# An attention and feed-forward layer whose two phases become one instruction block, with earlier weight turns and masks built in two parts

**Profile.** How to read it: one execution, slowest core, us unless ns; L and a number is a source line. 1 busy time by engine, 2 the same in 40 slices (tenths; PEclk the granted TensorE clock), 3 DMA queues, 4 the chain that set the end, 5 groups by cost and what they waited for, 6 DMA issues and landing times. The chain is left out here.

```text
span 788.8 us, 22751 instructions
## 1 busy us (share of the span) xinstructions
PE 718.7 (91%) x8759; PEld 496.6 (63%) x8800; DVE 628.0 (80%) x1425; ACT 533.9 (68%) x886; POOL 444.3 (56%) x456
## 2 busy tenths in 40 slices
PE   1899999999899988989838999999999999999996
PEld 1788888888888877878813444444444444444443
DVE  2566888888978899798685888888888888888886
ACT  2354656657666675666576777777777777777775
POOL 6276777777867778777752444444444444444442
PEclk9899999979989997999858999999999999999999
DMA  5122223321323320221000000000000000000001
GB/s 176 42 81 81 91 91 96 96 67 59 95 69 96 96 88 23 69 69 56 2 0 1 15 27 23 18 29 27 25 18 28 27 27 15 28 28 28 14 28 41
DMA packets 20987, 39.27 MB, mean 50 GB/s; under 512 B 2320, under 2 KB 2448, under 8 KB 20880
## 3 DMA queue, kind: packets, MB, share of 16 engines
q1 hardware_dynamic: 20880, 37.82, 14.8%
HBM read 29.43 MB, written 8.39 MB: 48 GB/s over the span
## 5 line engine op out<-in xcount | busy, mean ns | idle before, releaser
L957 POOL TENSOR_TENSOR fz<-inter,finv 128x512 fp8e4<-128x512 f32 x128 | 151.6, 1185 | 213.6 <-DVE finv L1006 213.6
L939 ACT ACTIVATE fzb<-fz 128x512 bf16<-128x512 fp8e4 x128 | 144.2, 1126 | 0.0
L428 PE MATMUL o_ps<-vals,pT 128*128 128x33 f32 x1024 | 132.0, 286 | 2.9 <-issue 2.8
L428 PEld LDWEIGHTS o_ps<-vals,pT 128*128 128x128 f32 x1024 | 128.5, 204 | 7.6 <-issue 3.9
L971 DVE TENSOR_TENSOR inter<-sg,u_ps 128x512 f32<-128x512 f32 x128 | 88.0, 688 | 56.3 <-ACT sg L926 50.3
L895 PE MATMUL g_ps<-gateT,hT 128*128 128x512 bf16 x497 | 130.0, 381 | 2.3 <-PEq L165 1.3
L913 PE MATMUL y_ps<-downT,iT 128*128 128x512 bf16 x499 | 130.9, 382 | 0.8 <-issue 0.2
L895 PE MATMUL u_ps<-upT,hT 128*128 128x512 bf16 x499 | 130.1, 380 | 0.7
L946 ACT ACTIVATE iT<-t_ps 128x512 bf16<-128x512 bf16 x128 | 76.4, 597 | 77.9 <-PE t_ps L903 77.9
L686 DVE TENSOR_REDUCE nmax<-s_ps 128x8 f32<-128x1024 f32 x64 | 75.3, 1218 | 28.3 <-PE s_ps L381 28.3
L646 POOL TENSOR_TENSOR wy<-wM,wy 128x512 f32<-128x512 bf16 x48 | 54.6, 1166 | 73.0 <-DVE wM L806 73.0
(11 more groups left out here) (89 smaller groups left out, 1222.3 us busy)
## 6 DMA issues: line engine op xcount, KB each, us to landing
x<-x_dram SPq DMA_DIRECT2D x32, 256.0 KB, 2.7
ctx<-ctx_dram SPq DMA_DIRECT2D x32, 256.0 KB, 2.9
out_dram<-y SPq DMA_DIRECT2D x32, 256.0 KB, 2.0
wraw<-w_gate_dram SPq DMA_DIRECT2D x16, 256.0 KB, 3.4
wraw<-w_up_dram SPq DMA_DIRECT2D x16, 256.0 KB, 3.7
wraw<-w_down_dram SPq DMA_DIRECT2D x16, 256.0 KB, 4.4
ident<-identity_dram SPq DMA_DIRECT2D x1, 64.0 KB, 1.9
```

The costliest lines, as they stand in the source:

```text
L428: mm = nc.tensor.matmul(outputs[:, head // HO, head % HO, :], pT[:, (n * 2 + half) % HALVES, r, g, :], vals[:, u, head, :], start=True, st ...
L939: nc.scalar.activation(blocks_last(zb[:, s, :]), z8[:, c % 3, :].rearrange("p (b j) -> p j b", b=NB), ACT.Copy).then_inc(zb_ready, 1)
L957: nc.gpsimd.tensor_tensor(z8[:, c % 3, :].rearrange("p (b j) -> p b j", b=NB), inter[:, s, :].rearrange("p (b j) -> p b j", b=NB), inv[:, ...
```

**Old kernel.**

| what | value |
| --- | --- |
| time, median of 3 runs | 786.43 us (786.24 to 787.48) |
| profiled execution, its own time | 790.77 us |
| span of the profiled execution | 788.8 us |
| PE busy | 718.7 us, 91% |
| DVE busy | 628.0 us, 80% |
| ACT busy | 533.9 us, 68% |
| POOL busy | 444.3 us, 56% |

**Reference program.**

```python
def _mx_linear(x, w):
    return jnp.einsum('bsh,oh->bso', _q_act(x), _q_w(w))   # both rounded in blocks of 32
...
x = x + _L0_xattn_ref(_layernorm(x, axis=-1), ctx_2048, ctx_2048)   # softmax(q k / sqrt(32), causal) v
# feed-forward on h = _layernorm(x):
gate = _mx_linear(h, w_gate)          # 512 -> 2048
up = _mx_linear(h, w_up)              # 512 -> 2048
inter = jax.nn.silu(gate) * up
x = x + _mx_linear(inter, w_down)     # 2048 -> 512
```

**Patch.** Both phases stand in one block. Chunks begin at step 38, four to each step, behind the attention stages of that step in each engine's list. The feed-forward buffers lie on attention buffers that are free by then (sg, inter and y on pT; the rounded rows on qT and kT; the products in the banks of the scores). Up to chunk 40 the chunks are turned in one PSUM bank, from then on in two in turn. Weights are loaded two steps earlier, and their three turns stand at lag 7, spread over TensorE's list; two small operations on the weights' factors go from DVE to POOL. Half of the masks are built before the statistics are waited for, the third mask is a scaled copy made on ACT, and TensorE waits for the masks before the first scores and no longer before its first transpose.

```diff
-W_LOAD = 4
-W_MAXIMA = 6
-W_FACTORS = 6
-W_NORM = 6
-W_POWERS = 7
-W_ROUND = 7
-W_BACK2 = 8
-W_CLAMP = 8
-W_TURN0 = 8
-W_TURN1 = 9
-W_TURN2 = 9
+W_LOAD = 2
+W_MAXIMA = 4
+W_FACTORS = 4
+W_NORM = 4
+W_POWERS = 5
+W_ROUND = 5
+W_BACK2 = 6
+W_CLAMP = 6
+W_TURN0 = 7
+W_TURN1 = 7
+W_TURN2 = 7
...
-CONSTS = 20
+CONSTS = 15
...
+CHUNK_STEP = 38
+CHUNK_LAGS = 7
+PER_STEP = 4
+TAIL = (TILES + TURN_H - CHUNK_STEP) * PER_STEP
...
+def steps(stages, chunk_stages):
+    for step in range(CHUNK_STEP + ceil((CHUNKS + CHUNK_LAGS) / PER_STEP)):
         for lag, stage in stages:
             if 0 <= step - lag < TILES:
                 stage(step - lag)
+        first = (step - CHUNK_STEP) * PER_STEP
+        for chunk in range(first, first + PER_STEP):
+            for lag, stage in chunk_stages:
+                if 0 <= chunk - lag < CHUNKS:
+                    stage(chunk - lag)
...
+        rows_pT = pT[:, :, :, :, :].rearrange("p a b g c -> p (a b g c)")
+        sg, inter, y = (rows_pT[:, i * 2 * D:(i + 1) * 2 * D].rearrange("p (s d) -> p s d", d=D)
+                        for i in range(3))
...
+        g_ps, u_ps, y_ps = banks[:, 0:2, :], banks[:, 2:4, :], o_ps
+        t_ps = (turn[:, :].bitcast(BF16), turn16)
...
+        def t_bank(c):
+            return c % 2 if c > TAIL else 0
...
         def _(pe):
             pe.wait_ge(identb_ready, 3)
-            pe.wait_ge(consts_ready, CONSTS)
-            pe.wait_ge(picks_ready, 1)
...
             def scores(n):
                 u = n % 2
+                if n == 0:
+                    pe.wait_ge(consts_ready, CONSTS)
+                    pe.wait_ge(picks_ready, 2)
...
+            def products(c):
+                tile, m, s = c // CH, c % CH, c % 2
+                cols = slice(m * D, (m + 1) * D)
+                if c == 0:
+                    pe.wait_ge(tw_free, TILES // 2 * KINDS)
+                    pe.wait_ge(exp_done, TILES * 2)
+                if m == 0:
+                    pe.wait_ge(th_free, tile + 1)
+                wait(pe, inter_ready, c - 1)
...
+            def turn_chunk(c):
+                pe.wait_ge(iq_ready, c + 1)
+                wait(pe, iT_ready, c if t_bank(c - 1) == t_bank(c) else c - 1)
...
-            steps([(SCORE, scores), at(W_TURN1, turn_weights, 1), (TURN_Q, turn_q), at(WEIGH, weigh, 0),
-                   at(W_TURN2, turn_weights, 2), (TURN_K, turn_k), (SCORE, turned_scores),
-                   (SCORE, turn_maxima), (SCORE, mask_turned), (SCORE, subtract_maxima),
-                   at(WEIGH, weigh, 1), at(W_TURN0, turn_weights, 0), (TURN_H, turn_hidden)])
+            steps([(SCORE, scores), at(W_TURN0, turn_weights, 0), (TURN_Q, turn_q), at(WEIGH, weigh, 0),
+                   at(W_TURN1, turn_weights, 1), (TURN_K, turn_k), (SCORE, turned_scores),
+                   at(W_TURN2, turn_weights, 2), (SCORE, turn_maxima), (SCORE, mask_turned),
+                   (SCORE, subtract_maxima), (TURN_H, turn_hidden), at(WEIGH, weigh, 1)],
+                  [(0, products), (5, turn_chunk), (6, down)])
...
+            def scale_mask(n):
+                if n > 0:
+                    return
+                act.wait_ge(consts_ready, CONSTS)
+                nc.scalar.activation(masked_t, future_t, ACT.Copy, scale=MASKED / 100 / -ABSORB
+                                     ).then_inc(picks_ready, 1)
...
-            steps([(HIDDEN, hidden), at(W_TURN1, copy_weights, 1), (TURN_Q, copy_q),
-                   (NORMALISE, normalise), at(W_TURN2, copy_weights, 2), (TURN_K, copy_k),
-                   (WIDEN_H, widen), (COPY_VALS, copy_values), (SCORE, copy_maxima), (SCORE, exponentials),
-                   at(W_TURN0, copy_weights, 0), (TURN_H, copy_hidden)])
+            steps([(HIDDEN, hidden), at(W_TURN0, copy_weights, 0), (TURN_Q, copy_q),
+                   (NORMALISE, normalise), at(W_TURN1, copy_weights, 1), (TURN_K, copy_k),
+                   (WIDEN_H, widen), (TURN_K, scale_mask), (SCORE, copy_maxima), at(W_TURN2, copy_weights, 2),
+                   (SCORE, exponentials), (TURN_H, copy_hidden), (COPY_VALS, copy_values)],
+                  [(1, silu), (5, copy_chunk), (3, widen_chunk), (2, factor)])
...
+            def more_masks(n):
                 if n > 0:
                     return
                 pool.wait_ge(shift_ready, 1)
+                build_masks(2)
+                build_masks(3)
                 pool.wait_ge(consts_ready, CONSTS)
+
+            pool.wait_ge(consts_ready, 7)
+            build_masks(0)
+            build_masks(1)
+            pool.wait_ge(consts_ready, 11)
```

More of the change, by code:

```diff
@@ L25 @@
 from contextlib import ExitStack
+from math import ceil
 import numpy as np
@@ L135, in build @@
         identb = sb("identb", [P, P], BF16)
[L137 to L146, removed]
+        layers(nc, tensors, x_rows, ctx_rows, out_rows, w_gate, w_up, w_down, identity,
+               x1, hT, gateT, upT, downT, ident, identb)
+def steps(stages, chunk_stages):
+    for step in range(CHUNK_STEP + ceil((CHUNKS + CHUNK_LAGS) / PER_STEP)):
         for lag, stage in stages:
@@ L279, in attention_phase @@
         wq_ready = sem("wq_ready")
+        gate_ready = sem("gate_ready")
+        up_ready = sem("up_ready")
+        silu_ready = sem("silu_ready")
+        inter_ready = sem("inter_ready")
+        famax_ready = sem("famax_ready")
+        fpowr_ready = sem("fpowr_ready")
+        finv_ready = sem("finv_ready")
+        ffac_ready = sem("ffac_ready")
+        fz_ready = sem("fz_ready")
+        fzb_ready = sem("fzb_ready")
+        fzb_clamped = sem("fzb_clamped")
+        iq_ready = sem("iq_ready")
+        t_ready = sem("t_ready")
+        iT_ready = sem("iT_ready")
+        down_done = sem("down_done")
+        y_free = sem("y_free")
+        out_done = [sem(f"out_done{u}") for u in range(2)]
         TURN_ORDER = ((0, W_TURN0), (1, W_TURN1), (2, W_TURN2))
@@ L336, in _, with store @@
             load_ctx(1)
-            steps([(0, load_next_x), (LOAD_CTX, load_next_ctx), (W_LOAD, load_weights)])
+            def store(c):
+                tile, u = c // CH, c // CH % 2
+                if c % CH != CH - 1:
+                    return
+                sp.wait_ge(y_free, tile + 1)
+                sp.dma_start(out_rows[tile * P:(tile + 1) * P, :], y[:, u, :]
+                             ).then_inc(out_done[u], 16)
+            steps([(0, load_next_x), (LOAD_CTX, load_next_ctx), (W_LOAD, load_weights)],
+                  [(0, store)])
+            for u in range(2):
+                sp.wait_ge(out_done[u], 16 * TILES // 2)
         @block.tensor
@@ L453, in turn_hidden @@
                 mm.then_inc(th_ready, 1)
-            steps([(SCORE, scores), at(W_TURN1, turn_weights, 1), (TURN_Q, turn_q), at(WEIGH, weigh, 0),
-                   at(W_TURN2, turn_weights, 2), (TURN_K, turn_k), (SCORE, turned_scores),
-                   (SCORE, turn_maxima), (SCORE, mask_turned), (SCORE, subtract_maxima),
-                   at(WEIGH, weigh, 1), at(W_TURN0, turn_weights, 0), (TURN_H, turn_hidden)])
+            def products(c):
[7 more added lines that the diff above has]
+                wait(pe, inter_ready, c - 1)
+                for w, to, done in ((gateT, g_ps, gate_ready), (upT, u_ps, up_ready)):
+                    for k in range(NK):
+                        mm = nc.tensor.matmul(to[:, s, :], hT[:, tile, k * P:(k + 1) * P],
+                                              w[:, k, cols], start=(k == 0), stop=(k == NK - 1))
+                    mm.then_inc(done, 1)
@@ new lines, in turn_chunk @@
+            def turn_chunk(c):
+                pe.wait_ge(iq_ready, c + 1)
+                wait(pe, iT_ready, c if t_bank(c - 1) == t_bank(c) else c - 1)
+                if c == 0:
+                    pe.wait_ge(n_copied, TILES)
+                if c == TAIL + 1:
+                    pe.wait_ge(th_free, TILES)
+                for k in range(NK):
+                    mm = nc.tensor.transpose(t_ps[t_bank(c)][:, k * P:(k + 1) * P],
+                                             iq[:, c % IQ, k * P:(k + 1) * P], identb[:, :])
+                mm.then_inc(t_ready, 1)
@@ new lines, in down @@
+            def down(c):
+                tile, m = c // CH, c % CH
+                if c == 0:
+                    pe.wait_ge(weighed, TILES)
+                if m == 0:
+                    wait(pe, y_free, tile - 1)
+                pe.wait_ge(iT_ready, c + 1)
+                for k in range(NK):
+                    mm = nc.tensor.matmul(y_ps[:, tile % 2, :], iT[:, c % IT, k * P:(k + 1) * P],
+                                          downT[:, m * NK + k, :], start=(m == 0 and k == 0),
+                                          stop=(m == CH - 1 and k == NK - 1))
+                mm.then_inc(down_done, 1)
@@ L545, in copy_weights, with silu, factor, widen_chunk @@
                                      ACT.Copy).then_inc(tw_free, 1)
-            steps([(HIDDEN, hidden), at(W_TURN1, copy_weights, 1), (TURN_Q, copy_q),
```

(174 more changed lines are left out.)

49 lines of the change are left out of this document (31 added, 18 removed).

**Forecast.** TensorE was taken to bound both phases, but not the stretch between them. From 786.4 us, 16 (drain), 3 (start) and 5 (new order) were subtracted, giving about 762 us, range 750 to 775 us, chance of faster 0.93.

**After the run.** Run time went up by 3.5%.

The changed kernel takes 815.64 us (median of four, 808.76 to 823.59) against 786.34 us before: ratio 1.0354, 95% interval 1.0249 to 1.0459. It is slower. Ratios and their intervals leave out executions more than 1.5% above the fastest of the same kernel (here 823.59), and medians count them. The profiled execution took 808.76 us with a span of 807.0 us.

A forecast was written before the change was run, and what follows sets the result against it.

The forecast's parts named there:

- 3 us at the start: Before TensorE's first transpose, which waits 15.5 us: fewer selects behind the statistics and earlier masks should give 3 us.
- 5 us from the new order of the weight turns: Attention steps: waits around weight turns and hidden turns (9.3 and 8.5 us) and for maxima (6.7 us) may lose 5 us.
- case for slower, 792 us: Mixed steps make engines wait in turn, 3 us for each of ten; first weights delay first scores; chance of slower 0.05.
- term of 16 us for the drain: Stretch between attention and feed-forward: starting the first products right behind the last attention products gives 16 us.
- 24 us of earlier start: Between the last attention product (394.0 us) and first gate weights (418.7 us): up to 24 us fall away.
- 4 us for the turns that TensorE does among the chunks: First 40 chunks: TensorE's moved transposes cost about 4 us, estimated from 13.0 us busy at half clock.
- 4 us for stalls: First 40 chunks: fixed engine orders and nearly full helpers (DVE and ACT) cost another 4 us.
- price of the mixing: First 40 chunks: moved work, 17.8 us DVE and 19.5 us ACT, just fits idle time of about 20 and 25 us.

**Why the prediction was wrong.**

The prediction was 762 us, faster, by three gains: 16 us from beginning the feed-forward chunks right behind the last scores, 3 us at the start, and 5 us from the new order of the weight turns. The kernel took 815.6 us. Below, the first and the last mark are the first and the last start of the matmuls that subtract the maxima from the scores, and the attention part is what lies between them.

**The main cause: one copy moved to the end of a step, which made the weights late.** The change moves ScalarE's copy of the values from the middle of its step to the end. SyncE waits for this copy before it loads the next ctx, and issues the weights behind that load. So the weights came late, and DVE's maxima of the weights waited 36.7 us for them, where they had not waited at all; the attention part grew by 24.1 us. With this copy alone put back the kernel took 774.6 us and not 815.6, DVE's wait fell to 5.6 us and the attention part by 31.9 us. With the copy left late but the weights issued ahead of ctx it took 778.7 us, so nearly all of the cost is the queue behind the ctx load. The copy moved alone, in the kernel before, made that kernel 1.6 to 3.1% slower, about 18 us, with 32.2 us of the same wait.

The prediction failed in the step that took the reordering of the lists for a gain, 5 us, and put no cost against it: it read the waits that the old order had and not the loads that the old order had allowed to start in time. In the rows of before nothing shows this slack, as the weights' maxima had no wait at all. Its case for slower, 792 us, was that engines wait for each other in the mixed steps and that the first weights delay the first scores. Both came, but small (10.8 us in eight waits, and 5.2 us), and with the copy put back the kernel that had them both was faster than before.

**The term of 16 us for the drain, the pipeline's last steps, was too large.** The prediction counted 24 us of earlier start, less 4 us for the turns that TensorE does among the chunks and 4 us for stalls. The earlier start was right: with the values' copy put back the first gate product starts 8.8 us behind the last mark, where 33.4 us passed before, 24.6 us sooner. The step that failed is the price of the mixing: 17.8 us of DVE's work and 19.5 us of ScalarE's would fit into the idle time beside 40 chunks, as the sums fit, with 8 us lost. From the first gate product to the end the chunks took 386.5 us, and 369.7 us before: 16.8 us longer. So the stretch behind the last mark gave 7.8 us and not 16.

How much of it is the overlap was seen with the chunks begun only at step 48, in the same single block. They then start 20.3 us later and take 17.2 us less, so that the overlap gave 3.1 us by these marks and nothing beyond the noise in the time, 774.6 us against 774.3 us. Of the 17.2 us, 10.6 us are TensorE's waits for DVE's multiply (10.8 us with the overlap, 0.2 us without), and 3.5 us the hidden rows' turns that now stand among the chunks (the prediction had 4); the rest was not traced. The view of a mixed stretch and of plain chunks, with the values put back, with the overlap and then without (busy us of TensorE, its weight loads, DVE, ScalarE, POOL):

```profile
440.00:480.00 40.00, 36.08 (x206) 17.68 (x211) 35.93 (x94) 33.32 (x59) 16.16 (x14) 1.00 0.06 21
```

```profile
440.00:480.00 40.00, 39.74 (x224) 19.87 (x227) 33.47 (x93) 31.60 (x57) 16.62 (x15) 1.00 0.07 27
```

In the mixed stretch DVE is busy 90% and TensorE 90%, at full clock: neither is full, and they wait for each other, as the products have two buffers and each engine has a fixed order. Seven of TensorE's eight waits for the multiply end with one that stood right behind attention stages of its step. Dealing these stages out among the chunks made it worse, 784.6 us, with 17.1 us of waits for the multiply. Whether another order would avoid the waits stays open.

Some of DVE's work grows there as well. Its clamp of the hidden rows took 284 ns (median of ten) without the overlap and 576 ns with it, up to 1,140 ns. In the timeline the long ones lie beside POOL's rounding of a chunk or of hidden rows and end about 0.15 us behind it, as the one at 463.32:

```profile
L923 DVE TENSOR_SCALAR zb<-zb x10: 280/284/695, 372.1 to 400.2; 128x512 bf16<-128x512 bf16 x10
```

```profile
L923 DVE TENSOR_SCALAR zb<-zb x10: 283/576/1140, 375.4 to 488.2; 128x512 bf16<-128x512 bf16 x10
```

```profile
463.12 1.19 POOL L818 TENSOR_TENSOR qT<-pT,finv 128x512 fp8e4<-128x512 f32 x1 [1.62 <-DVE finv L1030]
...
463.32 1.14 DVE L923 TENSOR_SCALAR zb<-zb 128x512 bf16<-128x512 bf16 x1
...
```

The Trainium skill, "SBUF — State Buffer", section "SBUF: two separate sides", says that GpSimd and some DVE operations take one pair of ports in turn, each for a whole instruction. These durations agree with it, though no run here took POOL's work away to prove it.

**The 3 us at the start became 0.7 us.** The first transpose did wait 8.8 us and not 15.5 us. But TensorE then waited 5.2 us ahead of the first mark for DVE's maxima of the scores, which had not been among its waits: the weights, two steps earlier, are in DVE's list ahead of them. The first mark came at 27.4 us and not 28.1 us.

**The 5 us for the order of the turns came near in size, but not by its mechanism.** With the values' copy put back the attention part is 349.8 us against 357.6 us before, 7.8 us shorter. The rows in which a turn of the hidden rows waited 9.3 us for a weight copy and a turn of the weights 8.5 us for DVE are gone, but TensorE's wait ahead of the weighted values went from 2.8 to 22.0 us. Between the marks its waits came to 25.8 us before and 28.2 us with the copy put back, so the new order moved the waits and took none away. What fell is the busy time for nearly the same matmuls, at a higher mean clock. The attention part before, in the changed kernel, and with the copy put back (TensorE's busy time first, its clock third from the end):

```profile
28.10:385.70 357.60, 331.51 (x6508) 297.21 (x6503) 298.71 (x551) 219.23 (x329) 259.69 (x276) 0.91 0.24 75
```

```profile
27.40:409.10 381.70, 335.13 (x6519) 304.07 (x6515) 286.50 (x521) 218.37 (x332) 266.69 (x306) 0.90 0.22 69
```

```profile
27.20:377.00 349.80, 321.54 (x6523) 290.63 (x6515) 294.62 (x521) 217.15 (x332) 267.17 (x306) 0.94 0.23 75
```

That the size came near is luck. Other executions of the kernel before, in the same runs, took 781.9 us at a mean clock of 0.953 over the span and 789.4 us at 0.939, so an unchanged kernel differs by as much from one execution to the next, the longer ones at the lower clock. Why the clock was higher, and what the earlier lags and the factors on POOL did, was not separated. With 0.9 us at the start and 7.8 us behind the last mark, the 7.8 us make the 16.5 us by which the profiled span with the copy put back is shorter than before, 772.3 us against 788.8 us.

**What to carry to other kernels.**

When a list of in-order work is reordered, follow every semaphore that a moved entry raises to the queue that waits for it, and to everything that stands behind that wait: here a 0.64 us copy, moved to the end of its step, held three loads and cost about 40 us between the medians, and about 18 us when it was moved alone in the kernel before. A row that shows no wait before says nothing about how much later its input may come. And for work moved beside another stage, compare the order and the buffers between the engines, not only their idle sums: 20 us of earlier start gave 3 us at the most here.

**What the runs showed of the hardware that was not expected.**

The granted clock of TensorE fell behind its waits, which adds to a stall's price. In one such step of the changed kernel TensorE had full clock (2.4 GHz) up to 225.7 us, stood waiting until 229.7, and was then granted 0.50 (1.2 GHz) up to 235 us, although it was busy throughout. The windows of the changed kernel (TensorE's busy time first, the clock third from the end):

```profile
225.70:229.70 4.00, 0.02 (x1) 0.02 (x1) 3.97 (x13) 1.39 (x3) 3.75 (x6) 0.94 0.39 131
229.70:235.00 5.30, 5.29 (x44) 4.97 (x44) 5.26 (x11) 0.97 (x2) 3.36 (x6) 0.50 0.03 7
```

With the values' copy put back a wait of 1.3 us in the same place, from 210.0 to 211.3 us, was followed by the same fall, to 0.50 from 214 to 218.5 us. Over the whole attention part, TensorE was busy 335.1 us in the changed kernel, at a mean clock of 0.90, and 321.5 us for as many matmuls with the copy put back, at 0.94. So of the 31.9 us by which that part differs, 18.3 us are TensorE's idle time (46.6 against 28.3 us), and 13.6 us are the same work at a lower clock, which a reading of the waits alone misses.

Idle time alone does not order the clock, though: the kernel before was idle 26.1 us in its attention part at 0.91, and the one with the copy put back 28.3 us at 0.94. No run changed the clock by itself.
